# Unused matmuls, weight loads and the last layer rearranged in a recommendation tower on eight cores

## The diff under test

Part by part: (1) the sixteen transposes of the small fields are two halves of eight, and `pick(0)` stands between them; (2) the low parts of the small fields are taken in two operations in place of five; (3) the unused matmuls ahead of the transposes are 2 + 3 + 2 in place of 9, the last two lots behind VectorE's reduction of the fourth and of the fifth bank, and two in place of one follow the second half; (4) the last piece of W1, and with it the dense weights behind it, wait for the gathers of phase 5 in place of phase 4; (5) layer 2 of the tower is turned (samples on the partitions), its bias is added by a matmul, and ReLU, the product with W_top3 and the sum are one VectorE operation, followed by a 32x32 transpose and a store of four pieces.

```diff
-WARM = (6, 1, 9, 1, 2, 1, 1)
+WARM = (6, 1, 2, 3, 2, 2, 2, 1, 1)
...
-        wt = sb("wt", [P, W_T1 + W_T2 + K2 + K2])
+        wt = sb("wt", [P, W_T1 + W_T2 + M2])
...
+        wt3 = wt[:, W_T1 + W_T2:W_T1 + W_T2 + M2]
+        dense = sb("dense", [ND + 1, M1 + NB + M2])
+        bias2 = dense[:, M1 + NB:M1 + NB + M2]
...
-        b_z, b_m1, b_m2, b_y = b_l1[NPH % 2], b_arr + [b_x], b_g, b_l1[(NPH - 1) % 2]
+        b_z, b_m1, b_m2 = b_l1[NPH % 2], b_arr + [b_x], b_l1[(NPH - 1) % 2]
...
             for p in range(W1_PIECES):
-                sp.wait_ge(s_gather[p + 1], 16 * plan[p + 1][3])
+                q = p + 1 if p + 1 < W1_PIECES else NPH - 1
+                sp.wait_ge(s_gather[q], 16 * plan[q][3])
...
-            sp.dma_start(out.rearrange("n o -> o n"), y[:, :]).then_inc(s_out, 16)
+            sp.dma_start(out.rearrange("(k n) o -> k (n o)", n=32), y_t[0:NB:32, :]).then_inc(s_out, 16)
...
+            pool.memset(y[:, :], 0.0).then_inc(s_y0, 1)
...
-            def small_low(k):
-                f, n, nh, c = banks[k]
-                dve.wait_ge(s_eshi, k + 1)
-                dve.tensor_tensor(es_parts[:, :, 32 + f:32 + f + n], es[:, :, f:f + n], es_parts[:, :, f:f + n].bitcast(F32),
+            def small_low(k0, k1):
+                f0, f1 = banks[k0][0], banks[k1][0] + banks[k1][1]
+                dve.wait_ge(s_eshi, k1 + 1)
+                dve.tensor_tensor(es_parts[:, :, 32 + f0:32 + f1], es[:, :, f0:f1], es_parts[:, :, f0:f1].bitcast(F32),
                                   ALU.subtract).then_inc(s_eslo, 1)
-            take_rows(0)
-            for k in range(1, NSB):
+            for k in range(NSB):
                 take_rows(k)
-                small_low(k - 1)
-            small_low(NSB - 1)
+            small_low(0, 2)
+            small_low(3, NSB - 1)
...
             dve.wait_ge(s_m2, 1)
-            dve.tensor_scalar(m2[:, 0, :], b_m2[0][:, 0:NB], bt2[:, 0:1], 0.0, ALU.add, ALU.max).then_inc(s_m2v, 1)
+            dve.wait_ge(s_y0, 1)
+            dve.scalar_tensor_tensor(m2[:, :], b_m2[:, 0:M2], 0.0, wt3, ALU.max, ALU.mult, accum_out=y[:, 0:1]).then_inc(s_ysum, 1)
+            dve.wait_ge(s_ysum, 1)
+            dve.transpose(y_t[:, :], y[:, :]).then_inc(s_y, 1)
...
-            act.wait_ge(s_m2, 2)
-            act.activation(m2[:, 1, :], b_m2[1][:, 0:NB], ACT.Relu, bias=bt2[:, 1:2]).then_inc(s_m2c, 1)
-            act.wait_ge(s_m3, 1)
-            act.activation(y[:, :], b_y[0:1, 0:NB], ACT.Copy).then_inc(s_y, 1)
...
-            def transpose_small():
-                pe.wait_ge(s_idn, 1)
-                pe.wait_ge(s_eslo, NSB)
-                for j in range(2):
-                    for m in range(DH):
+            def transpose_small(j):
+                if j == 0:
+                    pe.wait_ge(s_idn, 1)
+                    pe.wait_ge(s_eslo, 2)
+                for m in range(DH):
...
                 for k in range(K1):
                     pe.matmul(b_m1[k][:, 0:NB], wdense[:, k * P:(k + 1) * P], dense_t, start=True, stop=False)
+                pe.matmul(b_m2[:, 0:M2], dense_t, bias2, start=True, stop=False)
...
                 for i in range(K1):
                     pe.wait_ge(s_m1c, i + 1)
-                    for k in range(K2):
-                        m = pe.matmul(b_m2[k][:, 0:NB], wt2[:, i, k * P:(k + 1) * P], m1[:, i, :], start=(i == 0), stop=(i == K1 - 1))
-                        if i == K1 - 1:
-                            m.then_inc(s_m2, 1)
-                for i in range(K2):
-                    pe.wait_ge(s_m2v if i == 0 else s_m2c, 1)
-                    m = pe.matmul(b_y[0:1, 0:NB], wt3[:, i:i + 1], m2[:, i, :], start=(i == 0), stop=(i == K2 - 1))
-                m.then_inc(s_m3, 1)
+                    m = pe.matmul(b_m2[:, 0:M2], m1[:, i, :], wt2[:, i, :], start=False, stop=(i == K1 - 1))
+                m.then_inc(s_m2, 1)
...
             spare(WARM[2], b_x)
-            transpose_small()
+            pe.wait_ge(s_es, NSB - 1)
+            spare(WARM[3], b_x)
+            pe.wait_ge(s_es, NSB)
+            spare(WARM[4], b_x)
+            transpose_small(0)
             pe.wait_ge(s_pick, 1)
             pick(0)
-            spare(WARM[3], b_arr[2])
+            transpose_small(1)
+            spare(WARM[5], b_arr[2])
```

More of the change, by code:

```diff
@@ L93, in build @@
     SMALL = NF - BIG
-    K1, K2 = M1 // P, M2 // P
+    K1 = M1 // P
     BANKS = 3
@@ L113, in build @@
     assert all(x is not None for b, r in zip(pairs, rows) for x in b[:r // NF])
-    assert K1 == BANKS + 1 and K2 == 2 and GROUP * D == P and NB == P and COLS <= 448 and GMAX * P <= 512 and GMAX * HALF_N <= 512
+    assert K1 == BANKS + 1 and M2 <= 512 and GROUP * D == P and NB == P and COLS <= 448 and GMAX * P <= 512 and GMAX * HALF_N <= 512
     assert NSB == 5 and NBC == 4 and sum(highs) == P and BIG <= 32 and SMALL <= 32 and KG <= P and D == 16
@@ L166, in build @@
         w1 = sb("w1", [P, NF, H])
-        wt = sb("wt", [P, W_T1 + W_T2 + K2 + K2])
+        wt = sb("wt", [P, W_T1 + W_T2 + M2])
         wt1 = wt[:, 0:W_T1].rearrange("p (k n) -> p k n", k=2)
         wt2 = wt[:, W_T1:W_T1 + W_T2].rearrange("p (k n) -> p k n", k=K1)
-        wt3 = wt[:, W_T1 + W_T2:W_T1 + W_T2 + K2]
-        bt2 = wt[:, W_T1 + W_T2 + K2:W_T1 + W_T2 + 2 * K2]
-        dense = sb("dense", [ND + 1, M1 + NB])
+        wt3 = wt[:, W_T1 + W_T2:W_T1 + W_T2 + M2]
+        dense = sb("dense", [ND + 1, M1 + NB + M2])
         wdense = dense[:, 0:M1]
         dense_t = dense[:, M1:M1 + NB]
+        bias2 = dense[:, M1 + NB:M1 + NB + M2]
         x_parts = sb("x_parts", [P, NB * D], F32R)
@@ L182, in build @@
         m1 = sb("m1", [P, K1, NB])
-        m2 = sb("m2", [P, K2, NB])
-        y = sb("y", [1, NB])
+        m2 = sb("m2", [NB, M2])
+        y = sb("y", [NB, 32])
+        y_t = sb("y_t", [NB, 32])
         warm = sb("warm", [P, 512], BF16)
@@ L250, in build @@
         s_m2 = sem("mlp2_done")
-        s_m2c = sem("m2_second_half_ready")
-        s_m2v = sem("m2_first_half_ready")
-        s_m3 = sem("mlp3_done")
+        s_y0 = sem("y_cleared")
+        s_ysum = sem("y_summed")
         s_y = sem("y_ready")
@@ L338, in _ @@
                 f, c = f + n, c + n * nh
+            for p in range(2):
+                dve.tensor_copy(xd[p][:, :, :, NF], mask.unsqueeze(1).broadcast_to([P, GMAX, HALF_B])).then_inc(s_ones, 1)
             for k in range(NBC):
@@ L367, in split_low @@
                                   ALU.subtract).then_inc(s_glo, 1)
-            for p in range(2):
-                dve.tensor_copy(xd[p][:, :, :, NF], mask.unsqueeze(1).broadcast_to([P, GMAX, HALF_B])).then_inc(s_ones, 1)
             def multiply(p, n):
@@ L543, in look_up_small @@
                     m.then_inc(s_rows, 1)
-            def transpose_small():
-                pe.wait_ge(s_idn, 1)
-                pe.wait_ge(s_eslo, NSB)
-                for j in range(2):
-                    for m in range(DH):
-                        two = es_parts[:, 2 * m:2 * m + 2, :].rearrange("b d c -> b (d c)")
-                        t = pe.matmul(b_str[j][:, m * HB:(m + 1) * HB], two, ident[:, j * HB:(j + 1) * HB], start=True, stop=True)
-                    t.then_inc(s_str, 1)
+            def transpose_small(j):
[3 more added lines that the diff above has]
+                for m in range(DH):
+                    two = es_parts[:, 2 * m:2 * m + 2, :].rearrange("b d c -> b (d c)")
+                    t = pe.matmul(b_str[j][:, m * HB:(m + 1) * HB], two, ident[:, j * HB:(j + 1) * HB], start=True, stop=True)
+                t.then_inc(s_str, 1)
             def free_bank(at):
@@ L623, in tower_dense @@
                 pe.wait_ge(s_xd, NPH)
+                pe.wait_ge(s_htc, NPH)
                 for k in range(K1):
                     pe.matmul(b_m1[k][:, 0:NB], wdense[:, k * P:(k + 1) * P], dense_t, start=True, stop=False)
+                pe.matmul(b_m2[:, 0:M2], dense_t, bias2, start=True, stop=False)
             def tower():
@@ L680, in _ @@
                 if p == 0:
-                    spare(WARM[4], b_l1[1])
+                    spare(WARM[6], b_l1[1])
                     pe.wait_ge(s_w0r, 1)
@@ L693, in _ @@
                 layer1(NPH - 1, n)
-            spare(WARM[5], b_z)
+            spare(WARM[7], b_z)
             contract_d(NPH - 1)
             tower_dense()
-            spare(WARM[6], b_z)
+            spare(WARM[8], b_z)
             tower()
@@ L771, in by_partition @@
         return w.reshape(-1, P, w.shape[-1]).transpose(1, 0, 2).reshape(P, -1)
-    wt = _np.concatenate([by_partition(a["W_top1"][0:2 * P]), by_partition(a["W_top2"]), by_partition(a["W_top3"]),
-                          a["b_top2"].reshape(-1, P).T], axis=1)
+    wt = _np.concatenate([by_partition(a["W_top1"][0:2 * P]), by_partition(a["W_top2"]), _np.repeat(a["W_top3"].T, P, axis=0)], axis=1)
     wt1_dense = _np.concatenate([a["W_top1"][2 * P:], a["b_top1"][None]], axis=0)
+    bias2 = _np.zeros((ND + 1, M2), f32)
+    bias2[ND] = a["b_top2"]
```

(2 more changed lines are left out.)

## What the kernel has to compute

```python
e = stack([tbl_f[ids[:, f]] for f in range(39)], axis=1)      # (1024, 39, 16); 25 large tables, 14 small ones
h = e
for W in (W0, W1):                                            # two layers, 128 outputs each, over samples b, d = 16
    Wr = W.reshape(128, 39, h.shape[1])
    h = einsum('bfd,bqd,hfq->bhd', e, h, Wr); outs.append(h)
z = concatenate(outs, axis=1).sum(axis=2)                     # (1024, 256)
h = concatenate([z, dense_ctx], axis=1)                       # (1024, 272)
h = maximum(h @ W_top1 + b_top1, 0)                           # 512
h = maximum(h @ W_top2 + b_top2, 0)                           # 256
y = h @ W_top3                                                # (1024, 1)
```

## The kernel as it stood

| what | value |
|---|---|
| time, median of 3 runs | 81.01 us (80.94 to 81.88) |
| profiled execution | 80.69 us |
| its spans, cores 0 to 7 | 78.1, 77.6, 78.0, 78.6, 77.4, 77.2, 76.9, 78.6 us |
| mean granted TensorE clock, cores 0 to 7 | 1.0, 0.978, 1.0, 0.957, 0.978, 0.978, 0.978, 1.0 |
| TensorE busy, core 7 | 71.0 us (90%) |
| GpSimd busy, core 7 | 38.9 us (49%) |
| second layer, core 7: 78 matmuls of 128 columns | 8.9 us |
| granted clock of core 3 in the windows from 16 to 22 us | 0.50 |
| granted clock of core 7 in all windows | 1.00 |

### Its profile

How to read it: one execution, slowest core, us unless ns; L and a number is a source line. 1 busy time by engine, 2 the same in 40 slices (tenths; PEclk the granted TensorE clock), 3 DMA queues, 4 the chain that set the end, 5 groups by cost and what they waited for, 6 DMA issues and landing times.

```text
span 78.6 us, 1587 instructions; the slowest of 8 cores (76.9 to 78.6 us)
## 1 busy us (share of the span) xinstructions
PE 71.0 (90%) x610; PEld 63.2 (80%) x610; DVE 33.7 (43%) x84; ACT 31.0 (39%) x68; POOL 38.9 (49%) x54
## 2 busy tenths in 40 slices
PE   3996999899499999999999999919999899999980
PEld 1375877778397999899989998919998699999960
DVE  1584883459719902954297139223581300000010
ACT  2510255349046722638356644047564500001411
POOL 6387899998999989999889930000000000000000
PEclk9999999999999999999999999999999999999999
DMA  0789930443810482117411698400000000000000
GB/s 13 128 136 335 242 76 5 124 130 42 269 15 5 45 275 33 16 4 207 137 5 10 163 277 293 153 24 0 0 8 0 0 0 0 0 8 0 0 0 0
DMA packets 2821, 6.25 MB, mean 79 GB/s; under 512 B 904, under 2 KB 1539, under 8 KB 2686
## 3 DMA queue, kind: packets, MB, share of 16 engines
q1 hardware_dynamic: 1954, 5.91, 26.8%
q0 software_dynamic: 832, 0.24, 4.8%
q10 hardware_dynamic: 28, 0.01, 0.0%
HBM read 6.12 MB, written 0.00 MB: 78 GB/s over the span
## 4 chain that ended last, share of the span: by engine, by line
POOL 44%; PE 29%; DMA 13%; issue 7%; POOLq 2%; DVE 1%; ACT 1%
POOL xg L312 38%; PE b_l L632 11%; DMA xg<-in_table,idx 10%; PE b_l L602 7%; POOL spacer L315 7%; DMA misc<-in_misc 3%; PE b_g L615 2%; PE b_g L642 2%; POOLq L118 2%; PE b_arr L625 1%; PE b_arr L638 1%; PE b_arr L635 1%; PE b_l L647 1%; PE b_arr L587 1%; PE b_l L508 1%
## 5 line engine op out<-in xcount | busy, mean ns | idle before, releaser
L312 POOL DMA_INDIRECT xg<-in_table,idx x26 | 32.1, 1235 | 6.4 <-issue 4.9
L602 PE MATMUL b_l<-w,prod 117*128 117x128 f32 (+1 forms) x224 | 31.0, 282 | 0.2 <-DVE w L408 0.2
L602 PEld LDWEIGHTS b_l<-w,prod 117*128 117x128 f32 (+1 forms) x224 | 27.6, 191 | 1.7 <-issue 1.1
L383 DVE TENSOR_TENSOR prod<-arr,b_arr 117x384 f32<-117x384 f32 (+3 forms) x42 | 19.7, 504 | 15.8 <-ACT arr L451 12.2
L451 ACT ACTIVATE arr<-b_arr 117x384 f32<-117x384 f32 (+1 forms) x18 | 7.9, 454 | 5.6 <-PE b_arr L587 5.0
L463 ACT ACTIVATE g_sb<-b_g 128x480 f32<-128x480 f32 (+1 forms) x11 | 9.4, 948 | 1.6 <-PE b_g L615 1.6
L587 PE MATMUL b_arr<-x_parts,sels 128*117 128x384 f32 (+1 forms) x30 | 9.3, 370 | 0.3 <-ACT x_parts L441 0.3
L632 PEld LDWEIGHTS b_l<-g_sb,w 128*128 128x128 f32 x78 | 8.9, 192 | 0.0
L632 PE MATMUL b_l<-g_sb,w 128*128 128x128 f32 x78 | 8.9, 275 | 0.0
L578 PE MATMUL b_x<-xg_high,sels 125*64 125x80 f32 (+2 forms) x30 | 4.3, 230 | 2.7 <-DVE xg_low L366 2.7
L615 PE MATMUL b_g<-xd,h_t 64*128 64x160 f32 x64 | 6.0, 315 | 0.3 <-issue 0.3
(11 more groups left out here) (79 smaller groups left out, 64.7 us busy)
## 6 DMA issues: line engine op xcount, KB each, us to landing
w<-in_w SPq DMA_DIRECT2D x3, 640.0 KB
wt<-in_wt SPq DMA_DIRECT2D x1, 1026.0 KB
w<-in_w SPq DMA_DIRECT2D x1, 576.0 KB
w_raw<-in_w SPq DMA_DIRECT2D x1, 468.0 KB
xg<-in_table,idx POOLq DMA_INDIRECT x26, 4.1
small<-in_small SPq DMA_DIRECT2D x1, 400.0 KB, 7.3
small<-in_small SPq DMA_DIRECT2D x1, 384.0 KB, 5.7
w_raw<-in_w SPq DMA_DIRECT2D x1, 351.0 KB
```

What stands on the lines that cost most here:

```text
L312: pool.indirect_dma_start(xg[:, j, :], None, table, bass.IndirectOffsetOnAxis(ap=idx[0:KG, j:j + 1], axis=0)).then_inc(s_gather[p], 16)
L383: dve.tensor_tensor(prod[0:K, at % PROD_RING, 0:N], arr[p % 2][i][0:K, 0:N], b_arr[(ARRS * p + j) % BANKS][0:K, 0:N], ALU.mult).then_inc(s ...
L602: m = pe.matmul(b_l1[p % 2][:, g * H:(g + 1) * H], prod[0:K, at % PROD_RING, g * P:(g + 1) * P], w0[0:K, n * H:(n + 1) * H], start=(n == 0 ...
```

## A guess before measuring

Bounds: late gathered rows on core 7, the head on core 3. Core 7: 1.7 + 0.2 - 0.2 + 0.35 = 2.0 us; core 3: 1.0 - 0.2 + 0.35 = 1.1; 1.8 off 81.0 gives 79.2 us (78.1 to 80.5).

## Measured

Change in run time: -1.1%.

| | before | after |
|---|---|---|
| time, median of 4 runs | 80.97 us | 80.02 us |
| profiled execution | 80.69 us | 79.84 us |
| its spans, cores 0 to 7 | 78.1, 77.6, 78.0, 78.6, 77.4, 77.2, 76.9, 78.6 us | 76.6, 77.0, 76.6, 77.8, 77.1, 76.6, 77.0, 76.9 us |

The ratio is 0.989, with a 95% interval of 0.985 to 0.993: 1.1% faster, and clearly not by 2%. All eight cores but one gained 0.3 to 1.7 us of span; core 6 had 76.9 and has 77.0 us. The slowest gained 0.8 us, from 78.6 to 77.8 us.

A forecast was written before the change was run, and what follows sets the result against it.

The forecast's parts named there:

- The last rows: Core 7, phase 5: with the weights issued behind the gathers, TensorE no longer waits for the last gathered rows; 1.7 us less.
- The limit of 0.2 us taken from phase 3: Core 7, phase 3: at most 0.2 us can be saved by the head before TensorE waits for gathers.
- that of 0.5 us from phase 4: Core 7, phase 4: rows landed at 42.0 us, leaving at most 0.5 us before TensorE waits for gathers.
- The moved weights: Last W1 piece and dense weights: moved by 5 us, they land near 55 us, before the second layer at 63.7 us.
- The head: Start of core 3: fewer unused matmuls 0.4 us, later second transposes 0.9 us, one more unused matmul costs 0.2; about 1 us.
- The bias matmul: Ahead of the second layer: the added matmul costs 0.2 us of TensorE.
- The end: Last products and copy give way to a VectorE pass (0.5 us) and a small transpose (0.2 us): 0.35 us less.
- The sum: Whole kernel: core 7 2.0 us less, core 3 1.1 us less; 1.8 us taken off 81.0, giving 79.2 us.
- The way to not faster: Regrouped unused matmuls leave gaps; TensorE's clock halves from 15 us in more cores, costing some 3 us: 81.8 us.

## Afterwards

### Why the prediction held in its range and missed in its chances

The forecast was 79.2 us (78.1 to 80.5) with a chance of 0.58 for more than 2% faster; measured were 80.02 us, 1.1% faster.

**The main cause of the gain** is that a core no longer stands waiting for its last gathered rows, together with a head that is shorter and after which fewer cores lose their clock. In the profiled execution before, 576 and 1026 KB of weights stood ahead of the last gathers, and ScalarE rounded the last rows of core 7 at 52.29 us; with the weights behind them it was 48.15 us, and the last pick began at 50.34 in place of 52.91 us. With the weights alone put back in the changed kernel, all four runs (82.92 to 85.97 us) were longer than 13 of the 14 runs of the kernel before beside them, the shortest by 2.5%. The weights' move alone gave a ratio of 0.999 to the kernel before, the whole change 0.989 in its first comparison and 0.995 (0.989 to 1.002) in a second, where a gain of the time is thus not clear. No single part gives the gain in the time, because that is the time of the slowest of eight cores: the move alone lowered the mean span of cores with full clock from 77.77 to 77.23 us, but 30 of 48 cores still had a stretch at 1.2 GHz and the slowest stood at 78.65 us on average, before 78.83. The head's share follows only by subtraction: with full clock the whole change had 77.20 us, 0.03 us under the move alone, and its end costs about 0.45 us (below), so the head gave an estimated 0.5 us. No kernel with the new head alone was run.

**The last rows** (predicted: rows at about 47 us, 1.7 us less on core 7, and at most 0.2 us from the head). The mechanism was right, the size low: the rows were there at 48.15 us, still ahead of TensorE, and the pick began 2.57 us earlier. From the pick of phase 4 to that of phase 5 it fell from 9.68 to 7.68 us, and the head brought 0.57 us. The limit of 0.2 us taken from phase 3 didn't hold, as the rows of phase 3 came earlier too (rounded at 33.77 in place of 34.72 us); that of 0.5 us from phase 4 did within 0.1 us, and core 7 waits 0.26 us there now.

**The moved weights** (predicted: landed near 55 us, at no cost). On core 7 the last of them, those for the dense features, held TensorE until 60.02 us; the stretch from `contract_d`, the last contraction ahead of the second layer, to that layer took 2.85 us there (58.91 to 61.76) and 2.49 us on core 0, where nothing waited. That is 0.36 us on core 7, and none on the slowest core, core 3.

**The head** (predicted: about 1 us on core 3, which has no late rows). Core 3 reached the pick of phase 1 at 21.45 in place of 22.60 us, 1.15 us less. Its transposes did not move (13.61 and 13.66 us), so the 0.4 us counted for fewer unused matmuls was not found there. Its first pick began 0.85 us earlier, with the second eight transposes behind it, and the rest came later, where the clock stayed at 2.4 GHz in place of 0.50 of full speed. Why its reductions run about 1.2 us later than its lookups would allow, before and after, is open; it was core 3 that was the slowest or level with it in both profiled executions.

**The bias matmul** (predicted: 0.2 us). This term was too small by half. It fits a reading of the 78 records of the second layer as 78 matmuls of 0.11 us. They are 39 matmuls in two passes, 0.22 us for 128 columns, and the bias matmul has 256: the stretch from `contract_d` to the second layer grew from 2.05 us with the old end to 2.49 us, by 0.44 us.

**The end** (predicted: 0.35 us less, the store not priced). Up to the store's issue it was 0.48 us less. The store itself, in four pieces of 128 bytes from four partitions, took 1.98 us from issue to end, where the old one took 1.5 us; with a store from one row in the same kernel it was 1.45 us. This missing term took the whole gain of the end, and the bias matmul made it a loss of about 0.45 us on a core. With the old end in the changed kernel the time was 79.77 us, 0.985 of before (0.978 to 0.993), which fits but does not stand clear of the changed kernel's 0.989 (0.985 to 0.993). In the Trainium skill's page "DMA: Bandwidth & Descriptors", section "Specifications", a transfer reaches line rate from 512 bytes on and is a read-modify-write below that; the trace agrees in so far as four pieces below that size were slower than one of 512 bytes, but 0.34 of the 0.5 us lie in the issue (0.59 for 0.25 us), which that rule doesn't touch.

**The sum** (predicted: 2.0 us on core 7 and 1.1 us on core 3, of which 1.8 us was taken off). This is the step that put the chances wrong. The two cores were level at 78.6 us, so the core that gains less sets the time, and its 1.1 us gave 79.9 us, within 2%. Measured on core 3, from before to after: 1.22 us less up to `contract_d`, 0.45 us more from there to the second layer, where the bias matmul stands, 0.48 us less from there to the store's issue (in all 77.01 to 75.76 us), 0.45 us given back by the store, 0.8 us in the span. So its 1.1 us came near partly by luck: the head and the end gave more than was counted, the bias matmul and the store cost more.

**The way to not faster** (predicted: the regrouped unused matmuls leave gaps, more cores lose their clock, some 3 us each). The reverse happened: in the runs of the first comparison none of 24 cores had a drop, in the second 5 of 48, where the kernel before had 39 of 80. In a further group of runs, two variants with the new head had 14 of 48 and 5 of 24, the kernel before 48 of 72. What the prediction had right is that such a drop ruins a time when it comes late, at about half the price: with the weights put back, one after 50 us lengthened the stretch from the last pick to the second layer from 11.0 us on one core to 12.6 us on another.

### What to carry to other kernels

On a metric that is the slowest of eight cores, make the sum for every core that is level with the slowest and take the smallest saving; a part that helps the others only is worth nothing until the last core is freed too. Bulk loads issued while small gathers are still to come push these back, so they belong behind the last gather, if there is slack in which they can land: here they were issued at 48.1 to 49.0 us and needed at 59.7 us, and core 7 already waited 0.29 us for the last of them. Before an end is fused, price its store from issue to last instruction, and count passes, not records, for each matmul added.

### What the runs showed of the hardware that was not expected

- A stretch at the low clock costs what is left of it after the waits behind it. In the profiled executions, cores with one drop that began between 14 and 18 us were no slower than those that kept their clock: with the weights moved alone, two such cores had 76.7 and 77.6 us, the cores with full clock 76.4 to 77.9 us. Cores whose clock fell between 20 and 24 us had 77.8 and 78.4 us there, 77.7 us in the changed kernel with the old end (76.2 to 76.9 us with full clock), and 78.1 us in the changed kernel (76.6 to 77.8 us). Over the runs of the last one beside those of the kernel before, the difference is 1.4 us (78.56 against 77.20 us), in the kernel before 0.2 us (77.93 against 77.77 us). The wait is seen at the pick of phase 1: in the kernel before, TensorE of core 7 stood 1.02 us there for its split rows, that of core 4, after its slow stretch, 0.38 us.
- The clock fell after short gaps. Core 5 of the kernel with the weights put back had 1.59 us without a matmul and then had 0.65 and 0.50 of full speed in the two windows from 54 to 58 us; in the kernel before, core 7 stood 1.69 us at the same place and kept 1.00. The same gap may or may not be followed by a drop. The Trainium skill's page "TensorE: Matmul & The Clock Gate", section "What's actually happening", has the clock depend on how busy the engine has recently been; the drops after idle stretches agree with that, and the equal gap without one shows that the gap alone does not settle it.
- A store of 512 bytes cost 0.5 us more when it left from four partitions (1.98 against 1.45 us), most of it in the issue (0.59 against 0.25 us).
